# Cross-attention on one core: the last four head groups run as two halves of two heads by 256 keys

**Profiler page.** How to read it: one execution, slowest core, us unless ns; L and a number is a source line. 1 busy time by engine, 2 the same in 40 slices (tenths; PEclk the granted TensorE clock), 3 DMA queues, 4 the chain that set the end, 5 groups by cost and what they waited for, 6 DMA issues and landing times. The chain is left out here.

```text
span 706.5 us, 15754 instructions
## 1 busy us (share of the span) xinstructions
PE 647.8 (92%) x6372; PEld 404.1 (57%) x6372; DVE 476.3 (67%) x816; ACT 384.5 (54%) x541; POOL 28.8 (4%) x41
## 2 busy tenths in 40 slices
PE   6999989999999999999999999995999984499993
PEld 4655444555555555555555555443566664489992
DVE  3669889979999999999999998105435875010001
ACT  3343333357776777777767778892066751033230
POOL 2000000000000000000000000001330000100002
PEclk9999999999999999999999999998797996599997
DMA  6677787558243333334334310000990000855402
GB/s 199 182 211 203 205 217 179 148 142 207 49 103 89 67 85 90 75 75 102 81 68 92 73 19 2 2 3 13 331 294 2 1 1 1 285 191 167 169 23 76
DMA packets 58052, 79.87 MB, mean 113 GB/s; under 512 B 8440, under 2 KB 40184, under 8 KB 57976
## 3 DMA queue, kind: packets, MB, share of 16 engines
q1 hardware_dynamic: 57472, 77.71, 41.3%
q0 software_dynamic: 512, 1.18, 0.6%
HBM read 61.57 MB, written 17.30 MB: 112 GB/s over the span
## 5 line engine op out<-in xcount | busy, mean ns | idle before, releaser
L447 DVE TENSOR_REDUCE wq<-bank 128x1 f32<-128x512 f32 x464 | 289.7, 683 | 14.3 <-PE bank L576 13.0
L401 ACT ACTIVATE probs<-score_b 128x1024 f32<-128x1024 f32 x128 | 131.0, 1024 | 73.5 <-PE score_b L680 72.6
L688 PE MATMUL bank<-probs,values 128*17 128x256 f32 x2048 | 135.7, 382 | 0.0
L401 ACT ACTIVATE probs<-score_a 128x1024 f32<-128x1024 f32 x128 | 130.4, 1019 | 0.9 <-PE score_a L680 0.8
L576 PE MATMUL bank<-kst,qst 64*128 64x512 bf16 x336 | 97.2, 385 | 5.0 <-DMA kst<-k_parts 3.6
L688 PEld LDWEIGHTS bank<-probs,values 128*17 128x17 f32 x2048 | 47.6, 97 | 53.4 <-issue 27.7
L680 PE MATMUL score_a<-qst,kst 64*128 64x256 bf16 (+1 forms) x768 | 73.9, 270 | 1.1 <-ACT values L376 0.6
L619 PE MATMUL bank<-probs,wk 128*128 128x512 f32 x128 | 64.2, 634 | 5.6 <-DMA bk<-in_L_xattn_bk 5.6
L1473 ACT ACTIVATE hT<-h_bank,b 128x128 f32<-128x128 f32 x88 | 23.9, 382 | 70.3 <-PE h_bank L1533 70.3
L630 PE MATMUL score_a<-wv,probs 128*128 128x256 f32 x256 | 62.0, 389 | 0.0
L680 PE MATMUL score_b<-qst,kst 34*128 34x256 bf16 (+1 forms) x768 | 60.0, 271 | 1.4 <-ACT probs L401 0.8
(11 more groups left out here) (196 smaller groups left out, 684.7 us busy)
## 6 DMA issues: line engine op xcount, KB each, us to landing
w<-in_L_ffn_W SPq DMA_DIRECT2D x19, 1024.0 KB, 6.5
k_parts<-parts SPq DMA_DIRECT2D x32, 384.0 KB, 5.0
kst<-k_parts SPq DMA_DIRECT2D x64, 192.0 KB, 3.6
probs<-in_ctx SPq DMA_DIRECT2D x16, 512.0 KB, 4.4
kst<-k_parts SPq DMA_DIRECT2D x64, 128.0 KB, 3.8
kst<-k_parts SPq DMA_DIRECT2D x64, 64.0 KB, 3.7
slots<-zeros SPq DMA_DIRECT2D x1, 1408.0 KB, 9.6
y_slots<-ys SPq DMA_DIRECT2D x11, 128.0 KB, 1.7
```

Of the source, the lines that this page charges most:

```text
L401: act.activation(probs[r][:].rearrange("p h n -> p (h n)"), scores[u % 2], ACT.Exp).then_inc(s_ex, 1)
L447: v.reduce_max(maxes[:, k, c:c + 1], job_bank(job), AXX).then_inc(s_jd, 1)
L688: mm = pe.matmul(acc[32 * j:32 * j + D + 1, :], values[:, i // GROUPS * UNITS + u, i % GROUPS * HG + j, :], probs[u % len(probs)][:, j, :] ...
```

**Starting point.**

| | us |
|---|---|
| measured, median of 3 | 708.61 |
| profiled execution, its own time | 708.35 |
| span of that execution in the profile | 706.5 |
| TensorE busy | 647.8 (92%) |
| VectorE busy | 476.3 (67%) |
| of it the maxes' reductions (L447), 464 in the record, 683 ns each | 289.7 |
| ScalarE busy | 384.5 (54%) |
| of it the exponentials (L401), 256, 1,019 and 1,024 ns | 261.4 |

**Task.**

```python
# x: (2, 256, 256), ctx: (2, 4096, 256); 16 heads of 16 channels, float32
qh = (q @ Wq.T + bq).reshape(B, Nq, H, D).transpose(0, 2, 1, 3)      # q = layernorm(x)
kh = (k @ Wk.T + bk).reshape(B, Nkv, H, D).transpose(0, 2, 1, 3)     # k = v = ctx
vh = (v @ Wv.T + bv).reshape(B, Nkv, H, D).transpose(0, 2, 1, 3)
attn = jax.nn.softmax(jnp.einsum('bhqd,bhkd->bhqk', qh, kh) * D ** (-0.5), axis=-1)
out = jnp.einsum('bhqk,bhkd->bhqd', attn, vh)
x = x + out.transpose(0, 2, 1, 3).reshape(B, Nq, C) @ Wo.T + bo
```

**Patch.** Groups 4 to 7 run as two halves each. A unit is 2 heads by 256 keys (two key blocks, both in the same exponential); the first 16 units of the group do slot 0, the last 16 slot 1. Each half has its own maxima (32 maxes), shift, accumulation, copy and output. The two key blocks of a head are accumulated in separate rows and added on VectorE in out_half. The maxes are now spread over JOB_PAIRS = 117 pairs (65 with 4, 52 with 3), since the second half of the last group needs its shift only 8 pairs later; 11 pairs hold none. Keys of groups 6 and 7 are loaded by slot. The number of score, value and max products, and of exponentials, is as before. ScalarE's loop has one group in its body instead of two.

```diff
+        both = wk[:, 0, 0:4 * (D + 1)].rearrange("p (q r d) -> p q r d", q=2, r=2)
...
-        JOB_PAIRS = PAIRS * (NG - 1) - 3
+        HALVED = NG // 2
+        JOB_PAIRS = PAIRS * (NG - 1) + PAIRS // 2 - 3
...
+        BOTH = range(2)
+        def slots_done(m):
+            if m // GJOBS >= HALVED:
+                return (m % GJOBS // (GJOBS // 2),) if m % (GJOBS // 2) == GJOBS // 2 - 1 else None
+            return BOTH if m % GJOBS == GJOBS - 1 else None
         def shift_due(m):
-            return m // GJOBS - 1 if m >= GJOBS and m % GJOBS == SHIFT_LAG - 1 else None
+            if m > HALVED * GJOBS + SHIFT_LAG:
+                late = m % (GJOBS // 2) == SHIFT_LAG // 2 - 1
+                return ((m // GJOBS, (0,)) if m % GJOBS >= GJOBS // 2 else (m // GJOBS - 1, (1,))) if late else None
+            return (m // GJOBS - 1, BOTH) if m >= GJOBS and m % GJOBS == SHIFT_LAG - 1 else None
+        def max_of(m):
+            at = m % GJOBS
+            if m // GJOBS >= HALVED:
+                return at // (GJOBS // 2) * 4 + at % 4, at % (GJOBS // 2) // 4
+            return at % 8, at // 8
+        def heads_of(i, u):
+            return [(r, slot, slot, u) for slot in range(2) for r in range(2)] if i < HALVED else \
+                   [(r, u // PAIRS, kb, u % PAIRS * 2 + kb) for kb in range(2) for r in range(2)]
...
-            probabilities(0, True)
-            with act.Fori(0, (NG - 2) // 2) as it:
-                probabilities(it * 2 + 1, False)
-                probabilities(it * 2 + 2, False)
-            probabilities(NG - 1, False)
-            copy_output(NG - 1)
+            probabilities(0, first=True)
+            with act.Fori(1, HALVED) as it:
+                probabilities(it)
+            with act.Fori(HALVED, NG) as it:
+                probabilities(it, halved=True)      # also copies the output at unit PAIRS + 1
+            copy_output(NG * UNITS)
...
+            def out_half(job, slot, i, half):
+                dve.wait_ge(s_job, job + 1)
+                dve.wait_ge(s_jd, job)
+                rows = slot[:, 0:2 * P].rearrange("p (q r k d) -> p q r k d", q=2, r=2, k=2)
+                st.link(v.tensor_copy(both, rows[:, :, :, 1, 0:D + 1]))
+                st.link(v.tensor_tensor(both, rows[:, :, :, 0, 0:D + 1], both, ALU.add))
+                st.link(v.reciprocal(recip[:, :, 0:2], both[:, :, :, D]))
+                own = o[:, :, i, :, :].rearrange("p q (r s) d -> p q r s d", s=2)[:, :, :, half, :]
+                v.tensor_tensor(own, both[:, :, :, 0:D], recip[:, :, 0:2].unsqueeze(3).to_broadcast([P, 2, 2, D]),
                                 ALU.mult).then_inc(s_jd, 1)
...
-            def shift_jobs(job, i):
-                pe.wait_ge(s_sh, i + 1)
+            def shift_jobs(job, i, slots):
+                pe.wait_ge(s_sh, done_ahead(i) + 1 + (slots == (1,)))
                 for r in range(2):
-                    shift_job(job, r)
+                    shift_job(job, slots, r)      # 2 products of 128x128 instead of 4, for a half
...
                 if u == 0 and i > 0:
-                    pe.wait_ge(s_jd, shifted[i])
+                    pe.wait_ge(s_jd, shifted[i, 0])
+                if u == PAIRS and i >= HALVED:
+                    pe.wait_ge(s_jd, shifted[i, 1])
...
                     if pair == 0:
-                        wait_past(pe, s_af, i)
+                        wait_past(pe, s_af, done_ahead(i))
+                    if pair == PAIRS // 2 and i >= HALVED:
+                        pe.wait_ge(s_af, done_ahead(i) + 1)
```

More of the change, by code:

```diff
@@ L208, in body_jobs_at, with done_ahead @@
             return range(cuts[place], cuts[place + 1])
-        def shift_due(m):
-            return m // GJOBS - 1 if m >= GJOBS and m % GJOBS == SHIFT_LAG - 1 else None
+        BOTH = range(2)
[3 more added lines that the diff above has]
+            return BOTH if m % GJOBS == GJOBS - 1 else None
+        def shift_due(m):
+            if m > HALVED * GJOBS + SHIFT_LAG:
+                late = m % (GJOBS // 2) == SHIFT_LAG // 2 - 1
+                return ((m // GJOBS, (0,)) if m % GJOBS >= GJOBS // 2 else (m // GJOBS - 1, (1,))) if late else None
+            return (m // GJOBS - 1, BOTH) if m >= GJOBS and m % GJOBS == SHIFT_LAG - 1 else None
+        def done_ahead(i):
+            return i + max(0, i - HALVED)
         def job_bank(job):
@@ L220, in job_before @@
             return job - 3 if job < HEAD_JOBS else job - 2 if job >= HEAD_JOBS + 3 else 0
-        def of_job(m):
-            k = m % 8
-            return k % 2, k // 4, k // 2 % 2, m % GJOBS // 8
+        def max_of(m):
[3 more added lines that the diff above has]
+            return at % 8, at // 8
+        def of_job(m):
+            k, c = max_of(m)
+            return k % 2, k // 4, k // 2 % 2, c
+        def heads_of(i, u):
+            return [(r, slot, slot, u) for slot in range(2) for r in range(2)] if i < HALVED else \
+                   [(r, u // PAIRS, kb, u % PAIRS * 2 + kb) for kb in range(2) for r in range(2)]
         HALF = NKV // CHUNK
@@ L236, in load_queries, with load_keys @@
                                  q_parts[i, src * D:(src + 1) * D, heads, :]).then_inc(done, 16)
-        def load_keys(eng, i, q, done):
+        def load_keys(eng, i, q, done, by_slot=False):
             n = NKV // QUARTERS
-            own = slice(q * n, (q + 1) * n)
+            slots, own = slice(0, 2), slice(q * n, (q + 1) * n)
+            if by_slot:
+                slots, own = slice(q // 2, q // 2 + 1), slice(q % 2 * 2 * n, (q % 2 + 1) * 2 * n)
             for r in range(2):
-                heads = slice(2 * r, 2 * r + 2)
+                heads = slice(2 * r + slots.start, 2 * r + slots.stop)
                 at = HROWS * r
                 for part, row, rows in ((0, 0, 3 * D), (0, 3 * D, D), (1, 0, 2 * D)):
-                    eng.dma_start(kst[i % 2][part][at + row:at + row + rows, :, own],
+                    eng.dma_start(kst[i % 2][part][at + row:at + row + rows, slots, own],
                                  k_parts[i, 0:rows, heads, own]).then_inc(done, 16)
@@ L348, in _ @@
                     sp.wait_ge(s_sc, (i - 2) * UNITS + UNITS // QUARTERS * (q + 1))
-                    load_keys(sp, i, q, s_kq[i % 2][q])
+                    load_keys(sp, i, q, s_kq[i % 2][q], by_slot=i - 2 >= HALVED)
             sp.wait_ge(t["s_aw"], 16 * len(t["attn_src"]))
@@ L387, in _, with copy_output, probabilities @@
             act.wait_ge(s_kr, NCHUNK)
-            def copy_output(i):
-                act.wait_ge(s_pf, (i + 1) * UNITS + len(probs))
+            def copy_output(units):
+                act.wait_ge(s_pf, units + len(probs))
                 act.activation(acc_s, acc, ACT.Copy).then_inc(s_af, 1)
-            def probabilities(i, first):
+            def probabilities(i, first=False, halved=False):
                 for u in range(UNITS):
@@ L403, in probabilities @@
                     if u == 1 and not first:
-                        copy_output(i - 1)
-            probabilities(0, True)
-            with act.Fori(0, (NG - 2) // 2) as it:
-                probabilities(it * 2 + 1, False)
-                probabilities(it * 2 + 2, False)
-            probabilities(NG - 1, False)
-            copy_output(NG - 1)
+                        copy_output(i * UNITS)
+                    if u == PAIRS + 1 and halved:
+                        copy_output(i * UNITS + PAIRS)
+            probabilities(0, first=True)
[4 more added lines that the diff above has]
+            copy_output(NG * UNITS)
             act.activation(sd[:, :, 1], sd[:, :, 1], ACT.Sqrt)
@@ L443, in max_job, with make_shift, shift_job @@
             def max_job(job, m):
-                k, c = m % 8, m % GJOBS // 8
+                k, c = max_of(m)
                 dve.wait_ge(s_job, job + 1)
                 v.reduce_max(maxes[:, k, c:c + 1], job_bank(job), AXX).then_inc(s_jd, 1)
-            def make_shift(job):
+            def make_shift(job, slots):
+                ks = slice(4 * slots[0], 4 * slots[-1] + 4)
                 dve.wait_ge(s_jd, job)
-                st.link(v.reduce_max(mrow[:], maxes, AXX))
-                st.link(v.tensor_scalar(shift[:, :, 0], mrow[:], -1.0, None, ALU.mult))
-                v.scalar_tensor_tensor(out=shift[:, :, 1], in0=mrow[:], scalar=-1.0, in1=shift[:, :, 0],
+                st.link(v.reduce_max(mrow[:, ks], maxes[:, ks, :], AXX))
+                st.link(v.tensor_scalar(shift[:, ks, 0], mrow[:, ks], -1.0, None, ALU.mult))
+                v.scalar_tensor_tensor(out=shift[:, ks, 1], in0=mrow[:, ks], scalar=-1.0, in1=shift[:, ks, 0],
                                        op0=ALU.mult, op1=ALU.subtract).then_inc(s_sh, 1)
-            def shift_job(job, i, r):
+            def shift_job(job, i, slots, r):
                 row = HROWS * r + 2 * D
+                own = slice(slots[0], slots[-1] + 1)
                 dve.wait_ge(s_job, job + 1)
```

(82 more changed lines are left out.)

**Outcome.** New time over old: 1.0115, so slower.

| | before | after |
|---|---|---|
| median, us | 708.61 (11 runs, 701.87 to 710.13) | 716.78 (11 runs, 712.85 to 720.58) |
| span of the profiled execution | 706.5 | 715.2 |
| from the first score_b exponential to the last | 321.93 (154.50 to 476.43) | 328.36 (154.29 to 482.65) |
| from that last one to the first VectorE step of the next layer | 13.71 (490.14) | 15.13 (497.78) |
| from there to the end of the span | 216.4 | 217.4 |

The kernel became slower: ratio 1.0115, 95% interval 1.0083 to 1.0147. Of the 8.6 us between the two spans (706.52 and 715.15), 6.4 lie in the loop of the units, 1.4 in the handover behind it and 1.0 in layers that the change doesn't touch; the start is 0.2 us shorter. TensorE was granted its full clock over the whole loop in both executions, so the 6.4 us are not the clock.

A forecast was written before the change was run, and what follows sets the result against it. It took TensorE's in-order chain, nearly as full as VectorE, to limit pairs with maxes; spreading 1, half boundaries 4, group 3's shift 1 and the tail 0.7 made about 7 us slower: 715.3 us, range 707 to 720.

The forecast's parts named there:

- spreading the maxes over eight more pairs: Plain pairs of the loop: 308.1 us before, 309.2 after, so the spreading was to cost about 1 us.
- the rival: Loop pairs: VectorE is the bound, eight tail pairs save 16.5 us, boundaries cost 6, giving 698 us; faster had 0.13.
- the cost of a half's boundary: Groups 4 to 7: 1.7 us per half boundary against 2.4 whole, so 1.0 us more per group, 4 us.
- group 3's shift, late: Pair 47: thinner spreading brings group 3's shift to the pair whose scores wait for it, about 1 us of stall.
- The end of the loop: Tail: the last output and one more copy were to add about 0.7 us.
- The prediction's 6.7: Whole change: the added terms 1 + 4 + 1 + 0.7, which the prediction gave as about 7 us slower.

**Why the prediction was right, and which of its terms were off.**

The prediction was slower, 715.3 us in a range of 707 to 720; measured were 716.78 us against 708.61, a ratio of 1.0115.

**The main cause.** The kernel became slower by 8.2 us, mainly because each of the last four head groups got a second boundary: one more shift, copy-out and division. Work goes in pairs of units, a plain one taking about 2.45 us; in groups 4 to 7 the time over what the same pairs take without a boundary rose from 6.4 to 13.6 us, by 7.2. TensorE sets the length of every pair that holds maxes, and it takes its products in a fixed order: while VectorE made the output of a half in four steps (0.97 us), the next max waited for the bank that they read, score products that need nothing of it waited behind that max, and the pair took 2.98 us. Part of this is shown by leaving steps out: without the copy and the addition in a half's output (which leaves half the key blocks out of it) the loop was 3.0 us shorter and the handover behind it 1.3 us, and the ratio was 1.0017 where it was 1.0115; between the two profiled executions 1.4 us more lie outside both, without a known cause. It is not VectorE's load of reductions: with each reduction reading half its columns in both kernels, the rise in groups 4 to 7 was 7.1 us (4.3 to 11.3). Which steps make the other 4.2 us of the 7.2 is read from the rows and was not isolated. With only one group halved, the loop was 1.3 us longer than before, and groups 0 to 5 kept their times.

**Right: spreading the maxes over eight more pairs gains nothing by itself.** The prediction put it at 1 us more, since a pair with three maxes took 2.41 us and one with four 2.48, while VectorE idled 0.53 us beside the first. The sum of plain pairs did rise by 1.0 us (306.7 to 307.7). With every reduction at half width, so that four took 1.56 us and not 2.48, a pair still took 2.42 us: VectorE's load is worth 0.06 us of it, and the rival, that eight pairs would hide under VectorE's work for 16.5 us, is out.

**Under-sized: the cost of a half's boundary.** It was put at 1.7 us, so 1.0 us more in a halved group than the 2.4 of a whole boundary, 4 us in all. The four groups cost 7.2 us more, 1.8 each. A half's shift was taken to be cheaper for its half of the products. It was not: its pair takes 3.58 us, a whole group's 3.65, and with half-width reductions both take 3.32. And the output's two extra VectorE operations were given no price of their own, where they cost 3.0 us in the loop.

**Missed: the relief at the whole groups' boundaries.** The prediction had no gain anywhere. Making the shift of a group (three small VectorE operations) had stretched a pair to about 3.03 us in groups 0 to 2 before; with the thinner spreading that excess is gone, and groups 0 to 3 lose 1.8 us of excess. With the maxes packed again into 109 pairs the pairs of 3.03 us were back, and with half-width reductions in the kernel before they were gone too, so it is VectorE's load around the shift that made them.

**Right in kind: group 3's shift, late.** It was put at 1 us. The pair that holds it takes 4.88 us, where shifts of the other whole groups take 3.65, so 1.2 us; with all shifts one max earlier 0.7 us of it came back, at the price of 0.48 us at five of the half shifts.

**The end of the loop** was put at 0.7 us. The handover to the next layer grew by 1.4 us; with one halved group, which has the same last output, by 0.6. Of the 1.4 us, 0.4 are the two more VectorE steps of the last output. The other 1.0 us is in rows that the change leaves alone: eight transposes took 1.32 us, where they took 1.09 before, at a granted clock of 0.71 in the 5 us around them and 0.78 before, and the output projection to the next layer's first step took 7.63 us (490.15 to 497.78) against 6.87 (483.27 to 490.14).

The sum as measured: +1.0 plain pairs, +7.2 halved groups, -1.8 whole groups, +1.4 handover, +1.0 later layers, -0.2 start, 8.6 us between the spans (8.2 between the medians). The prediction's 6.7 came near it by luck in part: an under-sized term and a missed gain pulled opposite ways.

**What to carry to other kernels.**

When two engines look equally full in a steady stretch, find a unit of work that holds one piece less on one of them, and read what its period gives back: here one reduction of 0.62 us less gave 0.07 us. Splitting a stage in two doubles its boundary steps, and where independent products stand behind a step in one engine's order, the cost is the length of the chain of small steps more than their data: half the data of a shift cost as much as the whole (3.58 and 3.65 us). Ahead of a reordering, work out when each transfer is then wanted: reading one slot's keys first brought a buffer's last quarter forward by 24 maxes, and with the maxes packed into 109 pairs it cost a wait of 3.3 us and 1.3 us more at the lower clock behind it.

**What the runs showed of the hardware that was not expected.**

VectorE busy for 19.47 of 20 us (330 to 350 us, before) was not what set a pair: with half-width reductions it was busy 12.33 of 20 us, and the plain pair went from 2.48 to 2.42 us only. A reduction of 256 PSUM columns took 0.42 us and one of 512 took 0.68, so halving the width saves 0.26 of 0.68 us, and four in a row run at a pitch of 0.39 and 0.62 us. When TensorE had stood for 3.0 us waiting for keys, in the kernel with its maxes packed again, its granted clock fell from 1.00 to 0.51 (286.2 to 289.6 us), and 16 value products took 1.91 us and not 1.06, so the wait cost another 1.3 us after it had ended. Both kernels with half-width reductions had such a stretch at the start of the loop (0.50 from 153.9 to 157.3 us in the one with whole groups), which lengthened a pair by 1.5 us and was not there with full reductions; only the loops themselves, interval by interval, show it. From the last score_b exponential to the end, in code that is all but the same in every kernel, the profiled executions took 224.4 us (with 1.00 of the clock granted in the first 10 us) to 232.5 us (0.80), so small effects were read from the loop's own length and not from the total.
